# One decoder layer on eight cores: the first stage's weights, bias products and cross attention rearranged

### What does this kernel compute?

```python
def _quant_weight(w):                       # int4 per output channel
    s = jnp.max(jnp.abs(w), axis=-1, keepdims=True) / Q_MAX
    return _sym_qdq(w, s)
...
def proj(w_orig, w_dq_t, b):                # q, k, v; o in the same way
    y = result @ w_dq_t + ch_bias @ w_orig.astype(jnp.float32).T
    return y.reshape(-1, H)[:n] + b
...
# 32 heads of 16, 512 keys
probs = jax.nn.softmax(jnp.einsum('bqhd,bkhd->bhqk', Q, K), axis=-1)
ctx = jnp.einsum('bhqk,bkhd->bqhd', probs, V)
...
x = _layernorm(x + attn(x))                 # above, with chunks of 64 tokens decomposed to int4
x = _layernorm(x + xattn(x, ctx_1024))      # x @ softmax(query key^T), query and key from ctx_1024 alone
x = _layernorm(x + ffn(x))                  # Hadamard, int8 activations, ternary weights, 512 -> 2048 -> 512
```

### Which lines change?

A weight is rounded as it lies in memory, output channel on the partition, with a scale by partition on ScalarE, made bf16 on VectorE, and turned by TensorE in bf16. Before, VectorE scaled a turned copy by a row of scales that TensorE had spread. The product of the chunk biases has the weights as stationary operand and 8 (for o, 4) moving columns; its result is split into three bf16 terms on GpSimd and turned. Most of the cross attention's softmax and the v weight's steps move among the first 14 maxima; its division to step 6; its transposes behind the loop; the o weight's steps to steps 38 to 49. The loads are put in another order, the raw weight ahead of its turned copy.

```diff
         def dve_weight_scale(dve, i, w_raw):
             w = WEIGHTS[i]
-            dve.wait_ge(E(f"w_in_{w}"), 32)
+            dve.wait_ge(E(f"w_in_{w}"), 16)
             link(dve, dve.tensor_reduce(am[:], w_raw, AX.X, ALU.max, apply_absolute_value=True))
             link(dve, dve.tensor_scalar(s_col[w][:], am[:], 1.0 / QMAX, TINY, ALU.mult, ALU.max))
-            if i > 0:
-                dve.wait_ge(E("spread"), i)
-            dve.reciprocal(rs[:], s_col[w][:]).then_inc(E("rs_done"), 1)
+            dve.reciprocal(rs[:, i, :], s_col[w][:]).then_inc(E("rs_done"), 1)
             if w == "q":
                 dve.wait_ge(E("rs_done"), 1)
                 dve.tensor_scalar(s_col[w][:], s_col[w][:], HD ** -0.5, None, ALU.mult)
-        def act_spread(act, i, sbc):
+        def act_weight_round(act, i, w_raw, k):
             act.wait_ge(E("rs_done"), i + 1)
+            act.activation(w_raw[:, k, :], w_raw[:, k, :], ACT.Identity, bias=magic[:], scale=rs[:, i, k:k + 1]).then_inc(E("w_rounded"), 1)
+        def dve_weight_int(dve, i, w_raw):
+            dve.wait_ge(E("w_rounded"), KD * (i + 1))
             if i > 0:
-                act.wait_ge(E("rows_T"), i)
-            act.copy(sbc, rs[:].unsqueeze(2).to_broadcast([P, KD, P])).then_inc(E("spread"), 1)
-        def pe_rows(pe, i, sbc, bank):
-            pe.wait_ge(E("spread"), i + 1)
+                dve.wait_ge(E("w_turned"), 2 * i)
+            dve.tensor_scalar(w_flat[:], w_raw, -MAGIC, None, ALU.add).then_inc(E("w_flat"), 1)
+        def pe_turn(pe, i, part, bank):
+            pe.wait_ge(E("w_flat"), i + 1)
+            for j in range(2):
+                for k in range(KD):
+                    last = pe.transpose(bank.bitcast(BF16)[:, j * D + k * P:j * D + (k + 1) * P],
+                                        w_flat[:, k, (2 * part + j) * P:(2 * part + j + 1) * P], identb[:])
+            last.then_inc(E("w_turned"), 1)
+        def turned(bank):
+            return bank.bitcast(BF16)[:, 0:2 * D].rearrange("p (j o) -> p j o", j=2)
+        def act_turned(act, i, part, bank):
+            act.wait_ge(E("w_turned"), 2 * i + part + 1)
+            act.copy(w_int[WEIGHTS[i]][:, 2 * part:2 * part + 2, :], turned(bank)).then_inc(E("w_int"), 1)
+        def dve_turned(dve, i, part, bank):
+            dve.wait_ge(E("w_turned"), 2 * i + part + 1)
+            dve.tensor_copy(w_int[WEIGHTS[i]][:, 2 * part:2 * part + 2, :], turned(bank)).then_inc(E("w_int"), 1)
+        def pe_bias(pe, i, dec, wT, bank):
+            n = dec.n
+            pe.wait_ge(E(f"w_in_{WEIGHTS[i]}"), 32)
+            pe.wait_ge(E(dec.ev("bias")), 1 if i < 3 else 2)
+            for j in range(KD):
+                for k in range(KD):
+                    last = pe.matmul(bank[:, j * n:(j + 1) * n], wT[:, k, j * P:(j + 1) * P], dec.bias[:, k, :], start=k == 0, stop=k == KD - 1)
+            last.then_inc(E("bias_mm"), 1)
+        def dve_bias(dve, i, n, bank):
+            dve.wait_ge(E("bias_mm"), i + 1)
+            dve.wait_ge(E("b_in"), 16)
+            dve.tensor_tensor(b_sum[:, i, :, 0:n], bank[:, 0:KD * n].rearrange("p (k c) -> p k c", c=n),
+                              b_col[:, i, :].unsqueeze(2).to_broadcast([P, KD, n]), ALU.add).then_inc(E("b_sum"), 1)
+        def pool_split(pool, i, dec):
+            n = dec.n
+            total, rest = b_sum[:, i, :, 0:n], b_rest[:, i, :, 0:n]
+            terms = [b_terms[:, :, 32 * r:32 * r + n] for r in range(3)]
+            def linked(ins):
+                pool_steps[0] += 1
+                ins.then_inc(E("pool_step"), 1)
+                pool.wait_ge(E("pool_step"), pool_steps[0])
+            pool.wait_ge(E("b_sum"), i + 1)
+            pool.wait_ge(E("rs_done"), i + 1)
+            pool.wait_ge(E(dec.ev("rtb")), 1)
             if i > 0:
-                pe.wait_ge(E("w_scaled"), i)
-                pe.wait_ge(E("row_done"), i)
+                pool.wait_ge(E("bias_T"), i)
+            linked(pool.tensor_tensor(total, total, rs[:, i, :].unsqueeze(2).to_broadcast([P, KD, n]), ALU.mult))
+            linked(pool.tensor_tensor(total, total, dec.rtb[:].unsqueeze(1).to_broadcast([P, KD, n]), ALU.mult))
+            linked(pool.tensor_copy(terms[0], total))
+            linked(pool.tensor_tensor(rest, total, terms[0], ALU.subtract))
+            linked(pool.tensor_copy(terms[1], rest))
+            pool.tensor_tensor(terms[2], rest, terms[1], ALU.subtract).then_inc(E("b_terms"), 1)
+        def pe_bias_turn(pe, i, bank):
+            pe.wait_ge(E("b_terms"), i + 1)
             for k in range(KD):
-                last = pe.transpose(bank[:, k * P:(k + 1) * P], sbc[:, k, :], identf[:])
-            last.then_inc(E("rows_T"), 1)
-        def dve_weight_scaled(dve, i, wT, row, out):
-            dve.wait_ge(E("row_done"), i + 1)
-            dve.wait_ge(E(f"w_in_{WEIGHTS[i]}"), 32)
-            dve.tensor_tensor(out, wT, row.unsqueeze(1).to_broadcast([P, KD, D]), ALU.mult).then_inc(E("w_scaled"), 1)
-        def dve_weight_int(dve, i, scaled):
-            dve.wait_ge(E("w_scaled"), i + 1)
-            dve.tensor_scalar(w_int[WEIGHTS[i]][:], scaled, MAGIC, -MAGIC, ALU.add, ALU.add).then_inc(E("w_int"), 1)
-        def pe_bias(pe, i, dec, wT, b_row, bank):
-            w = WEIGHTS[i]
-            n = dec.n
-            pe.wait_ge(E(dec.ev("bias")), 1)
-            pe.wait_ge(E(f"w_in_{w}"), 32)
-            pe.wait_ge(E("b_in"), 16 * len(WEIGHTS))
-            if i == 1:
-                pe.wait_ge(E(dec.ev("tmax")), 1)
-            if i > 1:
-                pe.wait_ge(E("split0"), i - 1)
-            for k in range(KD):
-                pe.matmul(bank[0:n, :], dec.bias[:, k, :], wT[:, k, :], start=k == 0, stop=False)
-            at = 32 * i if i < 3 else 0
-            pe.matmul(bank[0:n, :], onesf[at:at + 1, 0:n], b_row[at:at + 1, :], start=False, stop=True).then_inc(E("bias_mm"), 1)
-        def act_row(act, i, dec, bank):
-            act.wait_ge(E("rows_T"), i + 1)
-            act.wait_ge(E(dec.ev("rtb_row")), 1)
-            if i > 0:
-                act.wait_ge(E("split0"), i)
-            act.activation(rs_row[0:dec.n, :], bank[0:dec.n, :], ACT.Copy, scale=dec.rtb_row[:]).then_inc(E("row_done"), 1)
-        def dve_split(dve, i, n, bank, row):
-            dve.wait_ge(E("bias_mm"), i + 1)
-            dve.wait_ge(E("row_done"), i + 1 if i < 3 else 5)
-            if i > 0:
-                dve.wait_ge(E("split_low"), i)
-            dve.tensor_tensor(b_tmp[0:n, 0, :], bank[0:n, :], row[0:n, :], ALU.mult).then_inc(E("split0"), 1)
...
-        bo_row = keep("bo_row", [1, D])
+                last = pe.transpose(bank.bitcast(BF16)[0:96, k * P:(k + 1) * P], b_terms[:, k, :], identb[:])
+            last.then_inc(E("bias_T"), 1)
+        def act_bias(act, i, bank):
+            act.wait_ge(E("bias_T"), i + 1)
+            act.copy(bias_parts[WEIGHTS[i]][:], bank.bitcast(BF16)[0:96, 0:D]).then_inc(E("bias_in"), 1)
...
-            MISC_AT.update({-10: ("q", 1), -7: ("k", 1), 13: ("q", 2), 15: ("k", 2), 29: ("q", 3), 31: ("k", 3)})
+            MISC_AT.update({-8: ("q", 1), -6: ("k", 1), 13: ("q", 2), 15: ("k", 2), 29: ("q", 3), 31: ("k", 3)})
             MISC_AT.update({min(16 * ct + 21, STEPS + LAG + 1): ("ctx", ct) for ct in range(KD)})
             MISC_AT.update({9: ("total", 0), 33: ("total", 1)})
+            MISC_AT.update({-1: ("v", 1), 2: ("v", 3), 45: ("turn", 0), 47: ("turn", 1), 49: ("so", 0)})
...
+            E_AT, BIAS_V_AT, W_V_AT, MAX_O_AT = -11, -13, -8, 38
+            V_AT = (-2, -1, 1, 2)
...
                     x_dec.pe_red(pe, psum[0])
-                    pe_rows(pe, 0, sbc, ROW_BANK)
                     x_dec.pe_top(pe, psum[1])
-                    pe_bias(pe, 0, x_dec, wT["q"], b_row, BIAS_BANKS[0])
-                    pe_bias(pe, 1, x_dec, wT["k"], b_row, BIAS_BANKS[1])
-                    pe_rows(pe, 1, sbc, ROW_BANK)
-                    pe.wait_ge(E("xw_in"), 16 * 5)
+                    pe.wait_ge(E("identb"), 1)
+                    pe_bias(pe, 0, x_dec, wT["q"], BIAS_BANKS[0])
+                    def xqk_mm(n):
+                        pe.wait_ge(E("xw_in"), 16 * 5)
+                        for k in range(2):
+                            last = pe.matmul(E_BANKS[n], xw[:, n, k, :], feat[:, k, :], start=k == 0, stop=k == 1)
+                        last.then_inc(E("xqk_mm"), 1)
+                    def e_mm(n):
+                        pe.wait_ge(E("xqk"), 2)
+                        if n == KD - 1:
+                            pe.wait_ge(E("e_exp"), 1)
+                        pe.matmul(E_BANKS[n], xqk[:, 0, n * P:(n + 1) * P], xqk[:, 1, :], start=True, stop=True).then_inc(E("e_mm"), 1)
                     for n in range(2):
-                        for k in range(2):
-                            last = pe.matmul(E_BANK[n], xw[:, n, k, :], feat[:, k, :], start=k == 0, stop=k == 1)
-                        last.then_inc(E("xqk_mm"), 1)
+                        xqk_mm(n)
```

(148 more changed lines are left out.)

200 lines of the change are left out of this document (68 added, 132 removed).

### What did one profiled run look like?

One profiled execution on the slowest core, in us unless ns is written; L12 is line 12 of the kernel. 1 busy time (PEld: TensorE's weight loads), 2 busy tenths in 40 slices (PEclk: granted clock), 3 DMA queues, 4 the chain that ended last, 5 costly groups with the idle time before them and its releaser, 6 DMA issues. The chain is left out here.

```text
span 275.9 us, 3484 instructions; the slowest of 8 cores (271.9 to 275.9 us)
## 1 busy us (share of the span) xinstructions
PE 211.4 (77%) x1256; PEld 110.5 (40%) x1256; DVE 177.3 (64%) x340; ACT 127.0 (46%) x223; POOL 82.1 (30%) x84
## 2 busy tenths in 40 slices
PE   0007888638999899899999997738794799979790
PEld 0002133133234444444444553113343588839550
DVE  2745999695616468799788381796667244506764
ACT  0003535715137995759635559533151844411420
POOL 6350024243106027845356720042534000000001
PEclk9999979957569869999999999995999579999996
DMA  5999996700400204525125603000000002340002
GB/s 160 266 308 297 326 331 208 267 0 4 149 3 1 79 0 124 169 93 175 59 76 162 211 20 146 0 0 0 1 0 0 2 0 76 99 133 1 2 0 76
DMA packets 13609, 27.74 MB, mean 101 GB/s; under 512 B 1492, under 2 KB 4500, under 8 KB 13592
## 3 DMA queue, kind: packets, MB, share of 16 engines
q1 hardware_dynamic: 13592, 27.51, 31.4%
HBM read 24.86 MB, written 0.52 MB: 92 GB/s over the span
## 5 line engine op out<-in xcount | busy, mean ns | idle before, releaser
L455 DVE TENSOR_REDUCE neg_max<-banks 128x1 f32<-128x512 f32 x64 | 41.8, 682 | 16.4 <-PE banks L447 16.3
L492 ACT ACTIVATE probs<-banks 128x512 f32<-128x512 f32 x64 | 35.9, 599 | 25.4 <-PE banks L482 25.2
L447 PE MATMUL banks<-k_heads,q_heads 32*128 32x512 f32 x128 | 44.5, 702 | 3.3 <-DVE neg_max L455 2.1
L482 PE MATMUL banks<-q_heads,k_heads 32*128 32x256 f32 x256 | 40.9, 417 | 0.7 <-ACT probs L492 0.7
L566 POOL TENSOR_SCALAR f_raw<-f_raw,f_rec 128x1024 f32<-128x1024 f32 x24 | 28.7, 1204 | 14.2 <-DVE f_rec L561 14.2
L482 PEld LDWEIGHTS banks<-q_heads,k_heads 32*128 32x128 f32 x256 | 24.7, 191 | 6.6 <-ACT probs L492 2.3
L543 ACT ACTIVATE f_dump<-f_raw 128x1024 bf16<-128x1024 f32 x24 | 25.5, 1067 | 1.9 <-PEq L635 1.9
L974 POOL TENSOR_TENSOR rstd<-vare,half 128x1 f32<-128x1 f32 x6 | 3.3, 551 | 74.3 <-DVE vare L970 74.3
L505 PE MATMUL banks<-probs,v_st 128*32 128x256 f32 x256 | 21.1, 406 | 2.2 <-ACT pv_sb L513 1.4
L577 POOL TENSOR_SCALAR f_int_all<-f_raw 128x1024 bf16<-128x1024 f32 x16 | 16.7, 1044 | 20.5 <-DVE f_raw L572 20.5
L447 PEld LDWEIGHTS banks<-k_heads,q_heads 32*128 32x128 f32 x128 | 12.3, 196 | 16.9 <-DVE neg_max L455 8.3
(11 more groups left out here) (246 smaller groups left out, 388.3 us busy)
## 6 DMA issues: line engine op xcount, KB each, us to landing
f_raw<-in_ffn_dram SPq DMA_DIRECT2D x24, 512.0 KB, 4.7
f_raw<-f_raw SPq DMA_DIRECT2D x16, 128.0 KB
f_int_all<-in_xT_dram SPq DMA_DIRECT2D x4, 256.0 KB, 4.7
f_int_all<-in_q_dram SPq DMA_DIRECT2D x1, 1024.0 KB, 9.6
f_int_all<-in_qT_dram SPq DMA_DIRECT2D x1, 1024.0 KB, 13.3
f_int_all<-in_k_dram SPq DMA_DIRECT2D x1, 1024.0 KB, 14.2
f_int_all<-in_kT_dram SPq DMA_DIRECT2D x1, 1024.0 KB, 16.9
f_raw<-in_v_dram SPq DMA_DIRECT2D x1, 1024.0 KB, 11.2
```

Of the source, the lines that this page charges most:

```text
L447: pe.matmul(s_bank[m % 3], heads_of["q"][g % 4][row_tile(j), qt * P:(qt + 1) * P], heads_of["k"][g % 4][row_tile(j), :], start=True, stop= ...
L455: dve.tensor_reduce(neg_max[:, g % 2, at:at + 1], s_bank[m % 3], AX.X, ALU.max, negate=True).then_inc(E("max"), 1)
L482: return pe.matmul(st_bank[n % 3][:, a * TQ:(a + 1) * TQ], heads_of["k"][g % 4][row_tile(j), kt * P:(kt + 1) * P], heads_of["q"][g % 4][ro ...
L492: act.activation(probs[:, 2 * part:2 * part + 2, j, :], st_bank[n % 3].rearrange("p (a t) -> p a t", t=TQ), ACT.Exp).then_inc(E("exp"), 1)
```

### What were the times without the change?

| | |
|---|---|
| median of 3 runs | 288.01 us (279.74 to 288.72) |
| the profiled execution's own time | 277.66 us |
| span in the profile, slowest core | 275.9 us (cores 271.9 to 275.9) |
| PE busy | 211.4 us (77%) |
| PEld (weight load) busy | 110.5 us (40%) |
| DVE busy | 177.3 us (64%) |
| ACT busy | 127.0 us (46%) |
| POOL busy | 82.1 us (30%) |

### What was predicted before the run?

The prediction took the part ahead of the exponentials as an unsaturated chain of handoffs between VectorE, TensorE and ScalarE. Its terms, 11 + 1 - 3 - 5 = 4 us, came off 279.74 us to give 276 us, likely 267 to 285.

### What happened to the run time?

Slower: a run takes 2.8% more time than it did.

The changed kernel took 286.81 us (median of 4 runs, 286.24 to 292.98), the kernel before 283.88 us in the runs taken with it (278.09 to 288.72). The ratio is 1.0281, with a 95% interval of 1.0214 to 1.0348: slower by 2.8%. Part of the runs of the kernel before (about 288 us) and one of the changed kernel (292.98 us) had cores at a lower clock, and the ratio leaves such runs out. The profiled execution took 286.24 us, against 277.66 us before.

The account below looks back on a forecast made before the run.

Parts of the forecast that it names:

- First scores 11 us earlier: Front of the kernel: with waits, row spreads, scaling passes and attention transposes removed, first scores begin at about 52 us, 11 earlier.
- One bias product takes about 6 us: Bias products with stationary weights: 16 float32 matmuls in two passes, about 6 us against 4.56 us before, so nothing won.
- The stretch from the first scores to the first turned scores: Ahead of the exponentials: loses o rows and two v tiles, gains v product, v's transposes, cross attention; about 22 us, 1 less.
- 3 us given back inside the maxima: Inside the maxima: two v tiles, o's transposes, the division and o's scale land there and cost about 3 us.
- 5 us behind the loop: After the maxima: the o product stands ahead of the transpose releasing the levels, for which the o projection waits; 5 us more.
- The way to the other side: Prelude stays a handoff chain with 6 us more TensorE work; division and o's scale stall in-order scores: 286 us, chance 0.21.

### Why was the prediction wrong?

The forecast was 276 us (267 to 285), a little faster; the kernel came out 2.8% slower, at 286.24 us in the profiled execution. The main cause: the first scores do begin 12.0 us earlier, but the work that was moved to get there went back onto the critical path in three places and cost 7.1, 5.2 and 6.0 us. With two of these undone and nothing else touched (most of the o weight's bias product ahead of the last context tile, the cross attention ahead of the first scores), the ratio to the kernel before went from 1.0281 to 0.9956.

- **First scores 11 us earlier: right.** Measured 12.0 us. On the slowest cores the maximum of q's weight began at 13.75 us without a wait, where it had begun at 17.80 after a wait of 5.16 us for the second copy; and the wait of 6.54 us for the divided cross attention is gone with the 3.67 us of transposes behind it. How the 12.0 us divide among these was not measured.
- **One bias product takes about 6 us: between the two lengths that it has.** On the slowest core it took 6.96 us for q and 6.92 us for o, 4.56 us for k and 4.67 us for v, with 32 matmul records each. Where the clock was 1.00 throughout it took 3.63 us (k, on another core), where it was 0.50 throughout 6.92 us (o). The old form took 3.60 to 4.56 us for its four matmuls, plus 1.02 us for the bias row.
- **The stretch from the first scores to the first turned scores, ahead of the exponentials, put at 22 us, 1 less than before: the step that failed most.** It took 29.7 us against 22.6. It was priced as if nothing were saturated there and a higher clock would cover the added work. But TensorE was full in it already before the change, busy for 14.22 of 15 us at a clock of 0.61, and after it for 29.2 of 31.1 us on a typical core, at a mean clock of 0.62. Each added matmul cost its full length, the energy products double. With the cross attention put back ahead of the scores the stretch took 24.3 us, with three quarters of v's product left out 24.7 us.
- **3 us given back inside the maxima: mis-sized.** It was 6.5 us: 0.7 up to exponential 36 of the 64, with the v tiles and the division of the attention in it, 5.2 between 36 and 48, where the o weight is rounded, and 0.6 after that. With the o weight's steps left out, the second stretch took 15.1 us instead of 21.0. TensorE's own work on them is small (1.2 us of transposes); most of the loss, 3.4 us, was idle time of TensorE behind VectorE's queue, through which the scores' maxima and the scale for ScalarE must pass, and the rest was their own work and a lower clock. Before the change VectorE was already busy for 26.2 of 30 us between 120 and 150 us on the slowest core, and the forecast charged little for 3.8 us more on it.
- **5 us behind the loop: right in mechanism, near in size.** The product ahead of the transpose that releases the levels cost 6.0 us, of which 5.2 came back when most of the product was moved forward (in the kernel before, six of the eight records of that product already stood there). 2.2 us were saved in return between the levels and the o projection, so the net was 3.8 us.
- **The way to the other side was named, at 286 us, with a chance of 0.21.** Its two parts were a chain of hand-offs with more of TensorE's work in it, and scores stalled by the division and the o weight's scale. The second part came: the o weight's maximum and scale stalled the scores. The first did not come as named: the runs show a TensorE that was busy at a low clock there. It split its 10 us between the two nowhere, so that 286 us was met is partly luck.

The saving of 2.2 us has rows behind it, before the change and after it.

```profile
181.10 1.04 DVE L198 TENSOR_SCALAR ctx_frac<-ctx_frac 128x16 f32<-128x16 f32 x1
...
182.49 2.40 DVE L212 TENSOR_TENSOR ctx_T<-ctx_T,ctx_cmax 128x256 f32<-128x256 f32 x4
...
183.46 1.14 POOL L314 TENSOR_TENSOR b_bf<-b_tmp,b_bf 4x512 bf16<-4x512 f32 x1 [1.36 <-ACT bias_parts_o L310]
```

```profile
190.54 0.17 DVE L198 TENSOR_SCALAR ctx_frac<-ctx_frac 128x16 f32<-128x16 f32 x1
```

VectorE's four scaling passes of the context took 2.40 us before, with an operation of 1.14 us running on GpSimd beside them, and 1.46 us after, where GpSimd had only short ones: 0.9 of the 2.2 us. Another 0.9 us is one small operation on VectorE (1.04 and 0.17 us) that also stood beside a GpSimd operation of 1.14 us, and 0.5 us the bias part's own operation (0.68 and 0.17 us). The Trainium skill, page "SBUF — State Buffer", section "Who interferes with whom", says that VectorE's tensor_tensor contends with GpSimd's reads when both of its inputs lie in SBUF; both do in the scaling passes, and the trace agrees.

What stays open: how the 5.2 us between exponentials 36 and 48 divide between VectorE's and ScalarE's part of the o weight. Taking the maximum in four pieces instead of one gave back 1.6 us of it, but three of the pieces went into the stretch ahead, which grew by 1.3 us; the remaining parts were not separated. Open too is what lowers the clock between the first scores and the first turned scores: it was low there with the full v product (0.68), with a quarter of it (0.73), and in the kernel before (0.73).

### What carries over to other kernels?

A lead at the front is worth what is left of it where the saturated loop begins and where it ends: follow the moved work to each place where it lands, and price it there, at that stretch's granted clock and in that engine's queue. Work that several engines wait behind, in an in-order list, costs its whole length however short the thing waited for is: here 0.26 us of transpose stood behind 6.92 us of product. Where a loop has one engine busy and another 87% busy, the second is no free room for a piece of 2.3 us.

### What did the runs show of the hardware?

- A float32 product with 128 stationary columns and 8 or 4 moving ones costs by its matmul records, two for each matmul: 32 records took 3.63 us at a full clock and 6.92 us at a half one (0.11 and 0.22 us each). 4 moving columns cost no less than 8 (6.92 and 6.96 us). At the full clock that is as long as the four matmuls of the old form, which moved 512 columns (3.60 us), and 1.0 us less than those with their bias row.
- The column of the granted clock and the durations can disagree: q's product took 6.96 us, as long as o's at 0.50, where the column says 1.00.
- The clock can be low while TensorE is busy. On core 2 of the changed kernel it was 0.66 and then 0.50 in windows in which TensorE's rows fill 5.00, 4.23 and 5.00 of 5 us; in the 5 us before, at 1.00, TensorE had been busy for 3.67 us. The Trainium skill, page "TensorE: Matmul & The Clock Gate", section "What's actually happening", says that the default state is throttled and that activity releases it. The trace agrees behind the loop, where the o product began on a TensorE that had been waiting for 4.83 us but for one transpose, and the clock was 0.50 to 0.56; among the first maxima it does not, as there the rows show activity at 0.50, and the measurement decides.
- The clock differed under instructions that nobody edited: with two energy products moved, the v tiles took 1.04 us on core 2 instead of 1.84, and the mean clock of the stretch was 0.72 instead of 0.68 by the median of the eight cores.
